# The gate's normalised rows on ScalarE instead of GpSimd, inside the attention steps

## The diff under test

In the attention steps the rows for the second gate are no longer written by GpSimd as (x - mean) * rstd in two tensor products, but by ScalarE as rstd * x + (-mean * rstd), one activation per tile with scale and bias per partition, ahead of the exponential of the same step. GpSimd computes the bias in two small products. GpSimd also gets a wait before it overwrites the scale, and the same semaphore `gn_ready` now comes from ScalarE.

```diff
+        minus_one = sb("minus_one", [P, TILES])
+        minus_mean = sb("minus_mean", [P, TILES])
...
+        step_scale_ready = sem("step_scale_ready")
...
+            pool.memset(minus_one[:], -1.0)
...
                     pool.wait_ge(mv_ready, b - FIRST_STEP)
+                    if have(-5):
+                        pool.wait_ge(gn_ready, GATES0 + b - 4)
+                    if have(-3):
+                        k = slice(4 * o + 2, 4 * o + 4)
+                        pool.tensor_tensor(minus_mean[:, k], mv[:, k, 0], minus_one[:, k], ALU.mult)
                     chain.then(rsqrt(4 * o, 4))
                     if have(-3):
-                        normalised(XN[:, 2 * b - 6:2 * b - 4, 0:D], b - 3, 4 * o + 2).then_inc(gn_ready, 1)
+                        pool.tensor_tensor(minus_mean_rstd[:, k], minus_mean[:, k], rstd[:, k], ALU.mult
+                                           ).then_inc(step_scale_ready, 1)
...
+            def step_norm(b, s):
+                act.wait_ge(step_scale_ready, b + 1)
+                for t in range(2):
+                    k = 4 * s + 2 + t
+                    last = nc.scalar.activation(XN[:, 2 * b + t, :], X[:, 2 * b + t, :], ACT.Identity,
+                                                bias=minus_mean_rstd[:, k:k + 1], scale=rstd[:, k:k + 1])
+                last.then_inc(gn_ready, 1)
+
...
                 if have(2):
                     at_copy(b + 2, s)
+                if have(-3):
+                    step_norm(b - 3, 1 - s)
                 if have(0):
                     exp(b, s)
```

## The computation

```python
def _layernorm(x): return (x - mean(x)) / sqrt(var(x) + eps)

x = x + 0.5 * ffn(_layernorm(x))
x = x + attention(_layernorm(x))
x = x + 0.5 * ffn(_layernorm(x))

def ffn(x):
    top_idx = argmax(x @ gate_w.T + gate_b + expert_bias)
    return sum over e of (top_idx == e) * (relu(x @ w1[e] + b1[e]) @ w2[e] + b2[e])
```

## Baseline

| | |
|---|---|
| time, median of 3 | 402.28 us (402.0 to 402.31) |
| the profiled execution's own time | 399.99 us |
| its span in the profile | 398.2 us |
| busy: PE, weight load, VectorE, ScalarE, GpSimd | 330.5, 305.5, 283.5, 248.9, 265.3 us |
| chain that ended last | PE 65%, issue 9%, ACT 9%, DVE 8%, POOL 5% |

### Its profile

The page is one execution under the profiler, slowest core; times in us unless marked ns, Lnnn a source line. Parts: engine busy times, 40 slices in busy tenths (PEclk is TensorE's granted clock), DMA queues, the critical chain, the costliest instruction groups (busy, mean ns, idle before and its releaser), DMA issues.

```text
span 398.2 us, 16728 instructions
## 1 busy us (share of the span) xinstructions
PE 330.5 (83%) x6222; PEld 305.5 (77%) x6222; DVE 283.5 (71%) x944; ACT 248.9 (63%) x579; POOL 265.3 (67%) x300
## 2 busy tenths in 40 slices
PE   0846779999999979799888988887569946999995
PEld 0735678999999867678777777776459946999995
DVE  3745458777778488778878887779944773777773
ACT  3607236777776699778877877675414523777773
POOL 7477778655456876557778798866583765455544
PEclk9999999999999999999999999999756986999999
DMA  7998563643360030000000000000033154443310
GB/s 204 362 331 241 158 209 116 174 128 103 111 183 22 6 107 5 4 5 5 3 30 32 30 31 33 30 30 31 31 100 103 44 188 118 133 117 100 96 42 10
DMA packets 33697, 37.86 MB, mean 95 GB/s; under 512 B 5549, under 2 KB 28210, under 8 KB 33616
## 3 DMA queue, kind: packets, MB, share of 16 engines
q1 hardware_dynamic: 26608, 23.11, 20.5%
q0 software_dynamic: 5568, 12.73, 9.3%
q10 hardware_dynamic: 1440, 0.95, 0.9%
HBM read 20.06 MB, written 17.63 MB: 95 GB/s over the span
## 4 chain that ended last, share of the span: by engine, by line
PE 65%; issue 9%; ACT 9%; DVE 8%; POOL 5%; DMA 3%; DVEq 1%; SPq 0%; POOLq 0%; ACTq 0%
PE PS L1220 60%; ACT QH L682 3%; POOL sorted_x L493 2%; PE PS L1269 2%; PE PS L1225 2%; ACT OT L709 2%; ACT ROWS L616 2%; POOL rstd L510 1%; DMA ROWS<-in_L_attn_x 1%; DMA sorted_x<-ROWS,slot 1%; PE PS L1315 1%; DVE E L1019 1%; PE PS L1369 1%; ACT VB L717 1%; ACT E L697 1%
## 5 line engine op out<-in xcount | busy, mean ns | idle before, releaser
L1220 PE MATMUL PS<-xT,w1s 128*128 128x128 f32 x624 | 87.9, 286 | 3.7 <-DVE w1s L963 2.9
L1220 PE MATMUL PS<-w2s,hT 128*128 128x128 f32 x624 | 84.9, 280 | 2.2 <-DVE xs L999 2.0
L1220 PEld LDWEIGHTS PS<-xT,w1s 128*128 128x128 f32 x624 | 80.2, 201 | 5.9 <-issue 3.1
L1220 PEld LDWEIGHTS PS<-w2s,hT 128*128 128x128 f32 x624 | 78.1, 196 | 2.8 <-issue 2.4
L493 POOL DMA_INDIRECT sorted_x<-ROWS,slot x64 | 63.3, 989 | 25.0 <-issue 16.2
L638 ACT ACTIVATE hT<-PS,B 128x128 f32<-128x128 f32 x156 | 49.0, 364 | 34.6 <-PE PS L1220 34.2
L982 DVE TENSOR_SCALAR hT<-PS,B 128x128 f32<-128x128 f32 x156 | 47.6, 346 | 29.6 <-PE PS L1220 27.8
L500 POOL DMA_INDIRECT out_x<-xs x39 | 38.6, 989 | 33.0 <-DVE xs L999 26.9
L500 POOL DMA_INDIRECT y_by_token<-xs x39 | 38.2, 979 | 28.1 <-DVE xs L999 24.0
L529 POOL TENSOR_TENSOR PU<-PT,C 128x1024 f32<-128x1024 f32 x16 | 32.3, 2017 | 28.3 <-DVE PT L1035 28.3
L645 ACT ACTIVATE w2s<-W 128x512 f32 x78 | 49.1, 629 | 0.0
(11 more groups left out here) (121 smaller groups left out, 666.4 us busy)
## 6 DMA issues: line engine op xcount, KB each, us to landing
xs<-sorted_x SPq DMA_DIRECT2D x78, 130.0 KB, 2.2
ROWS<-in_L_attn_x SPq DMA_DIRECT2D x8, 256.0 KB, 6.9
W<-in_L_ffn_w SPq DMA_DIRECT2D x1, 2048.0 KB
ROWS<-y_by_token SPq DMA_DIRECT2D x8, 256.0 KB, 4.3
sorted_x<-pads SPq DMA_DIRECT2D x2, 910.0 KB
sorted_x<-pads SPq DMA_DIRECT2D x12, 130.0 KB
sorted_x<-ROWS,slot POOLq DMA_INDIRECT x64, 2.7
y_by_token<-xs POOLq DMA_INDIRECT x39, 2.3
```

Source lines behind the costliest of these rows:

```text
L1220: return nc.tensor.matmul(*a, skip_group_check=True, **k)
```

## On the chip

The kernel now needs 1.2% more time.

| | before | after |
|---|---|---|
| time, median | 402.14 us (401.72 to 402.31, 4 runs) | 407.3 us (404.69 to 409.11, 4 runs) |
| ratio, 95% interval | | 1.0125 (1.0068 to 1.0182) |
| the profiled execution's own time, span | 399.99, 398.2 us | 404.69, 402.8 us |
| busy: VectorE, ScalarE, GpSimd | 283.5, 248.9, 265.3 us | 280.8, 261.2, 246.0 us |

The change makes the kernel about 5 us slower. GpSimd lost 19 us of work, ScalarE got 12. A trace is one execution; the one of the kernel after is the fastest of its four (404.69 us). In the kernel after, helper lines stand 10 to 20 further down: L709 is now L727, L1220 L1240, L1225 L1245, L638 L648; the new activations are L708.

The account below looks back on a forecast made before the run. TensorE works through most of a step and waits for ScalarE. 402.3 + 1.5 (steady steps) - 1 (VectorE) + 3.5 (drain) = 406.3 us, taken as 405.8 us, range 402.3 to 409.0.

Parts of the forecast that it names:

- GpSimd is off the path: Attention steps: TensorE waits for ScalarE, 6.7 us in 85 us; GpSimd itself waits 11.3 us for VectorE's PT.
- The drain costs 3.5 us: Woven end of attention: last three norms behind a ReLU stall TensorE 4.1 us, gaps return 0.6 us; +3.5 us at the end.
- the ReLU's modelled end: Drain: the ReLU ahead of the norms ends at 308.06, while TensorE comes to the gate's transposes at 307.49.
- +1.5 us for late scales: All steady attention steps together: ScalarE's new rows, waiting for the scale, push the exponential later; +1.5 us.
- -1 us for VectorE: Steady attention steps: VectorE's small operations, stretched by GpSimd's products before, get shorter; -1 us.
- my own rule: Steady attention steps: ScalarE's new rows are put at the end of rstd plus 1.5 us.
- The half microsecond that I took off: Final sum: 406.3 us was lowered to 405.8 us, since a stall may hide behind another.

Follow-up runs that it names:

- second run of the changed kernel: The changed kernel once more, no edit, beside the other experiments on one chip: 407.56 us (405.67 to 408.67), ratio 1.0124 against the kernel before.

## Looking back

### Why the prediction was right

**The main cause.** The change loses about 5 us (407.3 against 402.14 us), and most of it comes from the last three of the 16 pieces of 256 rows. Their norms stand behind a ReLU in ScalarE's order, in the steps of attention that are woven into the first tiles of the second expert layer (the drain). TensorE comes to the gate's transposes of these pieces and must wait for them 0.87, 1.30 and 1.30 us. With them the last scatters, for which TensorE waits anyway, come later (the stretch up to them grew by 3.2 us in the traces of the two kernels), and so does the end. Run beside each other, the kernel before took 401.32 us and the changed one 407.56 us. With these three pieces alone given back to GpSimd it took 403.21 us; with these three alone on ScalarE 406.40 us; with all sixteen on ScalarE and just these three moved ahead of the copy and the ReLU of their tile 402.85 us. So taking the stalls away gives back 4.3 to 4.7 us, and what is left is 1.0 to 1.9 us, for the other thirteen pieces.

The Trainium skill, in PSUM — Partial Sum Buffer, section Engine vs sequencer instructions, says that the queues of ScalarE, VectorE and GpSimd are strict FIFO. The trace of the changed kernel agrees: the scale for the last piece was ready at 312.5 us, and ScalarE wrote the rows from 316.47 us on, after a ReLU whose input came at 315.96 us.

**Point by point.**
- *GpSimd is off the path, so relieving it brings little.* Right. It lost 19 us of work, and its wait for VectorE's PT, the transposed exponentials, from 150 to 285 us grew from 22.7 to 41.1 us (second run of the changed kernel). No kernel with the lighter GpSimd was faster than the one before.
- *The drain costs 3.5 us: stalls of 1.1, 1.5 and 1.5 us less 0.6 us of gaps.* The mechanism was right. The stalls measured 0.87, 1.30 and 1.30 us, 3.47 together, smaller because a pair of norms takes 0.87 us, not 0.95, and starts 0.1 us before the ReLU's modelled end. The gap given back was 0.37 us, the wait for xT, the copied rows of the next tile, that stood after the second transpose. That makes 3.1 us, but taking the stalls away gave back 4.3 to 4.7. A term was missing; the traces point to TensorE's clock.
- *The missing term.* Take the stretch from the first expert matmuls of the second expert layer to the last computing of slots, which releases the last scatters. Without the stalls it took 21.2, 19.9 and 19.7 us (before; last three on GpSimd; norms moved ahead), with them 24.4, 25.3 and 24.7 us (after, twice; last three on ScalarE alone). The means differ by 4.5 us. The granted clock was 0.5, the 1.2 GHz level, when this stretch began, and rose to full 6.0, 3.2 and 2.9 us after its start without the stalls, but 7.0, 8.8 and 7.6 us with them. The same eight expert products take about 1.9 us at the low level and 1.06 at the high one. In the pair of traces of the two kernels compared here, where the rises lie only 1 us apart, about the length of the first stall, the stretch grew by 3.2 us, which is the stalls less the gap. In the second run of the changed kernel, against the one with the norms moved ahead, the rises lie 5.9 us apart and it grew by 5.6 us. So my estimate from these traces is that the clock added between nothing and about 2.5 us. That the stalls delay the rise fits six traces, but no run held the clock's part by itself.
- *Steady steps: +1.5 us for late scales, -1 us for VectorE.* Both effects show in the waits and busy times below, but no run separates them, so that their sum of +0.5 comes near is in part luck. With ScalarE doing thirteen pieces and GpSimd the last three the ratio was 1.0024 (0.9997 to 1.0050), +1.0 us, and by the medians +1.9; with all sixteen on ScalarE and no stalls it was 1.0034 (1.0003 to 1.0065), +1.4 us, and by the medians +1.5. I had put the new rows up to 0.7 us behind the present start of the exponential in most steps (by my own rule it is 1.2 us in the step at 214 us) and 2.4 us in the one where rstd takes 1.95 us. Which steps get a late scale differs between the changed kernel's two traces. In the faster one ScalarE waits for the scale 6.3 us in seven steps, 1.3 at most; in the second run 12.2 us in eight steps, and three of these waits are 2.3 to 2.4 us.

Two of these three long waits come from a near tie between GpSimd's rstd and VectorE's `E<-E,top`, which takes 1.2 us and subtracts the row maxima, both inputs in SBUF; in the third it was a small product ahead of rstd that took 1.14 us beside the same operation. One such step before, after, and in the second run of the changed kernel:

```profile
232.34 1.21 DVE L1028 TENSOR_TENSOR E<-E,top 128x1024 f32<-128x1024 f32 x1
232.50 1.95 POOL L510 TENSOR_TENSOR rstd<-var_eps,minus_half 128x4 f32<-128x4 f32 x1
...
232.67 1.25 DVE L1048 TENSOR_TENSOR E<-E,top 128x1024 f32<-128x1024 f32 x1
232.64 1.04 POOL L514 TENSOR_TENSOR rstd<-var_eps,minus_half 128x4 f32<-128x4 f32 x1
...
232.95 1.22 DVE L1048 TENSOR_TENSOR E<-E,top 128x1024 f32<-128x1024 f32 x1
233.07 2.00 POOL L514 TENSOR_TENSOR rstd<-var_eps,minus_half 128x4 f32<-128x4 f32 x1
```

In all six traces, from 160 to 300 us, every rstd that started between 0.02 us before and 0.16 us after this operation took 1.95 to 2.14 us, and every other one 1.01 to 1.04 us. It happened once in the trace before, never in the faster trace after, twice in the second run, three times in each of the two edited kernels without the stalls, and never with ScalarE in the drain only. So a shift of 0.1 us can make a scale 1 us later, and in the changed kernels the norms wait for that scale, and the exponential stands behind the norms. What these ties add to the time, no run shows by itself.

Waits in the attention steps, 150 to 285 us, first the kernel before, then the changed one in its second run: who waited for whom, total us, times, longest.

```profile
ACT E L697 <- DVE E L1028: 12.5, 13, 2.1
ACT QH L682 <- PE PS L1220: 12.3, 12, 1.9
...
DVE ROWS L1051 <- PE PS L1220: 17.0, 11, 2.5
DVE PT L1035 <- ACT E L697: 2.7, 8, 1.2
```

```profile
ACT ROWS L708 <- POOL minus_mean_rstd L558: 12.2, 8, 2.4
ACT QH L692 <- PE PS L1240: 7.1, 6, 2.0
...
ACT E L715 <- DVE E L1048: 1.1, 2, 0.8
...
DVE ROWS L1071 <- PE PS L1240: 13.8, 12, 1.8
DVE PT L1055 <- ACT E L715: 11.9, 13, 2.3
```

Ahead of the norms and the exponential ScalarE waits about as long as it did ahead of the exponential (13.3 against 12.5 us), but nearly all of it for GpSimd's scale, in 8 steps. The exponential comes later and VectorE's transposing of it waits 9 us more in all. Three things seem to take most of that up: ScalarE's idle time before the QH copies (12.3 to 7.1 us), VectorE's before it adds the residual (17.0 to 13.8 us), and VectorE's own work, 5.4 us less from 150 to 290 us (3.8 us less in the faster trace). At least part of the last comes with GpSimd's lighter step; r_a, a small operation of the expert choice, is the clearest, before and then in the second run after, with the mean ns of one behind the bar:

```profile
L838 DVE TENSOR_TENSOR r_a<-L,r_max 128x32 f32<-128x32 f32 x5 | 3.0, 601 | 0.0
```

```profile
L858 DVE TENSOR_TENSOR r_a<-L,r_max 128x32 f32<-128x32 f32 x5 | 0.9, 184 | 0.0
```

The Trainium skill, in SBUF — State Buffer, section SBUF: two separate sides, says that a VectorE operation with two SBUF inputs and a GpSimd operation that reads SBUF lock each other out for a whole instruction. The trace agrees in r_a, 601 ns beside GpSimd's large products and 184 without them, and in the rstd of the fence above, which takes about 1 us more when VectorE's operation has just begun.

- *The forecast as a whole*: 405.8 us against 407.3, inside the range of 402.3 to 409.0, slower as said. The drain's term was about 1 us short, the steady steps' 0.5 to 1.4 us. The half microsecond that I took off because a stall may hide behind another should have stayed: all three stalls were there in full.

### What to carry to other kernels

When work moves to another engine, compare for each place in that engine's order two times: when the instruction ahead of it ends, and when the consumer wants the result. Steady steps and the woven end have different orders; look at both, since here three of sixteen pieces made most of the loss, 4.3 to 4.7 of 5.0 to 6.2 us. If the new owner idles somewhere between the input's arrival and the consumer, put the work there: the same 0.87 us of norms cost TensorE no wait once they stood a few instructions earlier. And ask what the new owner now waits for: ScalarE's rows came to depend on a GpSimd result that is 1 us late whenever it ties with a VectorE operation.

### What was not expected of the hardware

- Short stalls of TensorE at the 1.2 GHz level may cost more than their length. With a stall of 0.87 us in the stretch the clock rose 7.0 to 8.8 us after the first expert matmul, without it 2.9 to 6.0 us. The 6.0 us of the kernel before, with no stall there, shows that something else moves it too.
- `pow` of 4 columns on GpSimd took 1.01 to 1.04 us in nearly all attention steps (160 to 300 us), but 1.95 to 2.14 us when it started from 0.02 us before to 0.16 us after VectorE's 1.2 us operation on two SBUF inputs. Products of 2 columns took 0.2 us as a rule and up to 1.00 us in the faster trace after, 1.14 us in the second run, beside the same operation.
